# A graph kernel's head scores: head weights held, rows of x1 moving, and the scores turned back

## The diff under test

The hi and lo parts of `wa` are put side by side in one tile `wa_both`. Its 64 columns (hi and lo, each a1 and a2 of 16 heads) are now the stationary side, and turned x1 is the moving side: own rows 256 columns wide, neighbours 384. Four products (all combinations of hi and lo) come of two instructions for each chunk. The results, 64 x 256 and 64 x 384, are copied from PSUM to SBUF (own on VectorE, neighbours on ScalarE) and turned back by five small float32 products with the matrices `heads_own` and `heads_near`, which also add the hi and lo rows. GpSimd makes those matrices early. The features of chunk 1 are moved ahead of the pair scores, and the turning stands behind the features of chunk 0. ScalarE's split of the output weights now stands behind its copy of the neighbour scores.

```diff
-        wa_part = [at(f"wa_{n}", 184 * K + 512 * i, [P, CT, 2 * H], F32R) for i, n in enumerate(("hi", "lo"))]
+        wa_both = at("wa_both", 184 * K, [P, CT, 2, 2 * H], F32R)
...
+        turned_own = at("turned_own", 104 * K, [4 * H, OB * P])
+        turned_near = at("turned_near", 105 * K, [4 * H, (OB + 1) * P])
...
+        ps_own, ps_near = acc[0:4 * H, 4, 0:OB * P], acc[0:4 * H, 3, 0:(OB + 1) * P]
...
+            for n, heads in enumerate((heads_own, heads_near)):
+                nc.gpsimd.tensor_tensor(heads[:], ident[0:4 * H, n * H:(n + 1) * H], ident[0:4 * H, (n + 2) * H:(n + 3) * H], ALU.add).then_inc(heads_made, 1)
...
             for c in range(CT):
                 lead_near(c)
+            act.wait_ge(near_scored, 2)
+            nc.scalar.copy(turned_near[:], ps_near).then_inc(scores_kept, 1)
             lead_out_weights(near)
...
             dve.wait_ge(near_scored, 1)
+            nc.vector.tensor_copy(turned_own[:], ps_own).then_inc(scores_kept, 1)
+            dve.wait_ge(scores_made, 1)
             step = Chain(dve, *near.weigh_step(0))
...
                 pe.wait_ge(rest_ready, OB)
                 pe.wait_ge(wsplit_lo, 2)
-                for b in range(OB):
-                    for c in range(CT):
-                        for n, (t, w) in enumerate(terms(own_hi[b], own_lo[b], *wa_part)):
-                            mm = nc.tensor.matmul(own_s1[:, b, :], t[:, c, :], w[:, c, 0:H], start=(b == 0 and c == 0 and n == 0), stop=False,
-                                                  skip_group_check=True)
+                for c in range(CT):
+                    for n, t in enumerate((own_hi, own_lo)):
+                        mm = nc.tensor.matmul(ps_own, wa_both[:, c, :, :].rearrange("p n h -> p (n h)"), t[:, c, :],
+                                              start=(c == 0 and n == 0), stop=(c == CT - 1 and n == 1))
+                mm.then_inc(near_scored, 1)
...
                 pe.wait_ge(rest_ready, OB + c + 1)
-                for g in range(OB + 1):
-                    group = slice(g * P, (g + 1) * P)
-                    for n, (t, w) in enumerate(terms(near_hi, near_lo, *wa_part)):
-                        mm = nc.tensor.matmul(got_s2[:, g, :], t[:, c, group], w[:, c, H:2 * H], start=False,
-                                              stop=(g == OB and c == CT - 1 and n == 2), skip_group_check=True)
+                for n, t in enumerate((near_hi, near_lo)):
+                    mm = nc.tensor.matmul(ps_near, wa_both[:, c, :, :].rearrange("p n h -> p (n h)"), t[:, c, :],
+                                          start=(c == 0 and n == 0), stop=(c == CT - 1 and n == 1))
                 if c == CT - 1:
                     mm.then_inc(near_scored, 1)
+
+            def turn_scores():
+
+                pe.wait_ge(scores_kept, 2)
+                pe.wait_ge(heads_made, 4)
+                for b in range(OB):
+                    nc.tensor.matmul(own_s1[:, b, :], turned_own[:, b * P:(b + 1) * P], heads_own[:], start=(b == 0), stop=False, skip_group_check=True)
+                for g in range(OB + 1):
+                    mm = nc.tensor.matmul(got_s2[:, g, :], turned_near[:, g * P:(g + 1) * P], heads_near[:], start=False, stop=(g == OB), skip_group_check=True)
+                mm.then_inc(scores_made, 1)
...
             features(0)
+            turn_scores()
+            features(1)
             score_pairs()
-            for c in range(1, CT):
+            for c in range(2, CT):
                 features(c)
```

More of the change, by code:

```diff
@@ L150, in graph_kernel @@
         near_lo = at("near_lo", 46 * K, [P, CT, (OB + 1) * P], F32R)
-        own_hi = [at(f"own_hi{b}", (52 + 4 * b) * K, [P, CT, P], F32R) for b in range(OB)]
-        own_lo = [at(f"own_lo{b}", (54 + 4 * b) * K, [P, CT, P], F32R) for b in range(OB)]
+        own_hi = at("own_hi", 52 * K, [P, CT, OB * P], F32R)
+        own_lo = at("own_lo", 56 * K, [P, CT, OB * P], F32R)
+        turned_own = at("turned_own", 104 * K, [4 * H, OB * P])
+        turned_near = at("turned_near", 105 * K, [4 * H, (OB + 1) * P])
         x1_less = [at(f"x1_less{u}", (60 + 2 * u) * K, [P, D]) for u in range(OB)]
@@ L252, in graph_kernel @@
         rstd = [little(f"rstd{u}", [P, 1], part="tail") for u in range(ROWS)]
+        heads_own = little("heads_own", [4 * H, H])
+        heads_near = little("heads_near", [4 * H, H])
         s1 = little("s1", [P, OB, H], part="second")
@@ L281, in graph_kernel @@
         own_t = [four(3), four(4)]
-        own_s1 = acc[:, 3, 0:OB * H].rearrange("p (b h) -> p b h", h=H)
-        got, got_s2 = [acc[:, b, :] for b in (5, 6, 0)], acc[:, 3, OB * H:(2 * OB + 1) * H].rearrange("p (g h) -> p g h", h=H)
+        ps_own, ps_near = acc[0:4 * H, 4, 0:OB * P], acc[0:4 * H, 3, 0:(OB + 1) * P]
+        own_s1 = acc[:, 1, 0:OB * H].rearrange("p (b h) -> p b h", h=H)
+        got, got_s2 = [acc[:, b, :] for b in (5, 6, 0)], acc[:, 1, OB * H:(2 * OB + 1) * H].rearrange("p (g h) -> p g h", h=H)
         pair_s2 = acc[:, 7, 0:OB * MORE * H].rearrange("p (b k) -> p b k", b=OB)
@@ L337, in graph_kernel @@
         lead_ready, rest_ready, near_scored = sem("lead_ready"), sem("rest_ready"), sem("near_scored")
+        scores_kept, scores_made = sem("scores_kept"), sem("scores_made")
         pair_spread, pair_scored, pair_weighed = sem("pair_spread"), sem("pair_scored"), sem("pair_weighed")
@@ L569, in _ @@
                                     pattern=[[DH, HC]], channel_multiplier=-1).then_inc(heads_made, 1)
+            pool.wait_ge(ident_made, 1)
+            for n, heads in enumerate((heads_own, heads_near)):
+                nc.gpsimd.tensor_tensor(heads[:], ident[0:4 * H, n * H:(n + 1) * H], ident[0:4 * H, (n + 2) * H:(n + 3) * H], ALU.add).then_inc(heads_made, 1)
             pool.wait_ge(root_step, 1)
@@ L723, in _ @@
             nc.scalar.copy(w_part[0][:], w_raw[:]).then_inc(wsplit_hi, 1)
-            nc.scalar.copy(wa_part[0][:], wa[:]).then_inc(wsplit_hi, 1)
+            nc.scalar.copy(wa_both[:, :, 0, :], wa[:]).then_inc(wsplit_hi, 1)
             checks(10)
@@ L758, in lead_own @@
                 act.wait_ge(*near.turned(b + 1))
-                nc.scalar.copy(own_hi[b][:], own_t[b]).then_inc(lead_ready, 1)
+                nc.scalar.copy(own_hi[:, :, b * P:(b + 1) * P], own_t[b]).then_inc(lead_ready, 1)
             def lead_near(c):
@@ L1086, in _ @@
             nc.vector.tensor_tensor(w_part[1][:], w_raw[:], w_part[0][:].bitcast(F32), ALU.subtract).then_inc(wsplit_lo, 1)
-            nc.vector.tensor_tensor(wa_part[1][:], wa[:], wa_part[0][:].bitcast(F32), ALU.subtract).then_inc(wsplit_lo, 1)
+            nc.vector.tensor_tensor(wa_both[:, :, 1, :], wa[:], wa_both[:, :, 0, :].bitcast(F32), ALU.subtract).then_inc(wsplit_lo, 1)
             less_diag(0)
@@ L1163, in rest_own @@
                 dve.wait_ge(lead_ready, b + 1)
-                nc.vector.tensor_tensor(own_lo[b][:], own_t[b], own_hi[b][:].bitcast(F32), ALU.subtract).then_inc(rest_ready, 1)
+                nc.vector.tensor_tensor(own_lo[:, :, b * P:(b + 1) * P], own_t[b], own_hi[:, :, b * P:(b + 1) * P].bitcast(F32), ALU.subtract).then_inc(rest_ready, 1)
             def rest_near(c):
```

## What the kernel has to compute

```python
x = layernorm(x + L0(x, adj, adj))            # 2048 x 512, called x1 in the kernel
# L1:
seq = (x @ W_seq).reshape(N, H, DH)           # H = 16, DH = 32
score1 = einsum('nhd,d->hn', seq, a1)
score2 = einsum('nhd,d->hn', seq, a2)
scores = leaky_relu(score1[:, :, None] + score2[:, None, :], 0.2) + (1 - adj) * MASK_VAL
attn = softmax(scores, axis=-1)
hidden = einsum('hij,jhd->ihd', attn, seq).reshape(N, 512)
x = layernorm(x + elu(hidden @ W_out + b_out))
```

## Where the time went without the edit

| | before |
|---|---|
| measured, median of three (us) | 280.96 |
| the profiled execution's own time (us) | 279.7 |
| its span, slowest core (core 1) (us) | 277.9 |
| spans of the eight cores (us) | 266.7 to 277.9 |
| PE / DVE / ACT / POOL busy (share of the span) | 78% / 63% / 47% / 8% |
| DVE's wait for the neighbour scores (L1188) | 8.0 us |
| DVE's wait for the pair scores (L1203) | 4.3 us |
| own-score product, weight load / product, median | 192 / 256 ns |

### Profiler output for the unedited kernel

The page is one execution under the profiler, slowest core; times in us unless marked ns, Lnnn a source line. Parts: engine busy times, 40 slices in busy tenths (PEclk is TensorE's granted clock), DMA queues, the critical chain, the costliest instruction groups (busy, mean ns, idle before and its releaser), DMA issues.

```text
span 277.9 us, 3083 instructions; the slowest of 8 cores (266.7 to 277.9 us)
## 1 busy us (share of the span) xinstructions
PE 216.6 (78%) x1035; PEld 178.7 (64%) x1035; DVE 174.9 (63%) x380; ACT 130.9 (47%) x241; POOL 23.4 (8%) x48
## 2 busy tenths in 40 slices
PE   0156988898778999998485999999919599995920
PEld 0144766777566888886364888887808499875810
DVE  1438899866997559640839495339397841199380
ACT  1538684779932350831654236435781145006700
POOL 7001010011210000300000001100001100000000
PEclk9997999999999999999886999999977957597995
DMA  4999997899930644498665717887847000005002
GB/s 143 282 324 333 347 323 286 297 259 320 295 121 0 183 131 104 114 286 294 111 179 155 159 67 128 230 284 207 238 82 269 2 0 0 2 0 151 0 13 76
DMA packets 19239, 47.22 MB, mean 170 GB/s; under 512 B 2176, under 2 KB 5264, under 8 KB 16784
## 3 DMA queue, kind: packets, MB, share of 16 engines
q1 hardware_dynamic: 17280, 41.44, 51.8%
q0 software_dynamic: 448, 2.62, 3.1%
q10 hardware_dynamic: 1488, 2.88, 2.9%
HBM read 46.41 MB, written 0.53 MB: 169 GB/s over the span
## 4 chain that ended last, share of the span: by engine, by line
DVE 31%; PE 23%; DMA 22%; ACT 12%; issue 8%; SPq 2%; POOL 0%; POOLq 0%; ACTq 0%; DVEq 0%
DMA t_part<-adj_t 16%; PE acc L1323 7%; PE acc L1337 6%; DMA a_ring<-adj 6%; DVE t_part L962 4%; DVE a_part L966 3%; ACT a_part L673 3%; ACT a_part L671 3%; ACT junk L631 3%; DVE v_lo L856 3%; DVE kept L837 3%; PE acc L1563 2%; DVE top_idx L869 2%; DVE top_val L866 2%; PE acc L1528 2%
## 5 line engine op out<-in xcount | busy, mean ns | idle before, releaser
L1323 PE MATMUL acc<-v_hi,late 128*128 128x512 f32 x112 | 47.1, 421 | 20.1 <-DVE v_lo L856 20.1
L1337 PE MATMUL acc<-v_hi,kept 128*128 128x512 f32 x144 | 57.8, 401 | 0.0
L1337 PE MATMUL acc<-v_lo,kept 128*128 128x512 f32 x144 | 57.0, 396 | 0.0
L671 ACT ACTIVATE a_part<-a_part,exps 128x512 f32<-128x512 f32 (+3 forms) x40 | 26.2, 655 | 57.1 <-DVE a_part L966 56.9
L1323 PE MATMUL acc<-v_lo,late 128*128 128x512 f32 x112 | 45.5, 406 | 0.0
L962 DVE SCALAR_TENSOR_TENSOR t_part<-a_part,t_part 128x512 f32<-128x512 f32 (+3 forms) x40 | 24.2, 605 | 26.4 <-DMA t_part<-adj_t 26.4
L1323 PEld LDWEIGHTS acc<-v_hi,late 128*128 128x128 f32 x112 | 22.2, 198 | 27.5 <-issue 22.9
L1337 PEld LDWEIGHTS acc<-v_hi,kept 128*128 128x128 f32 x144 | 27.7, 193 | 5.8
L1337 PEld LDWEIGHTS acc<-v_lo,kept 128*128 128x128 f32 x144 | 27.6, 192 | 5.7
L631 ACT ACTIVATE junk<-a_ring 128x2048 bf16<-128x2048 f32 x14 | 26.8, 1916 | 5.5 <-DMA a_ring<-adj 5.2
L673 ACT ACTIVATE a_part<-a_part,exps 128x512 f32<-128x512 f32 (+3 forms) x40 | 26.5, 662 | 1.3
(11 more groups left out here) (245 smaller groups left out, 339.2 us busy)
## 6 DMA issues: line engine op xcount, KB each, us to landing
a_ring<-adj SPq DMA_DIRECT2D x14, 1024.0 KB, 7.6
a_part<-adj SPq DMA_DIRECT2D x28, 256.0 KB, 5.6
t_part<-adj_t SPq DMA_DIRECT2D x28, 256.0 KB, 5.8
x_tile<-x SPq DMA_DIRECT2D x16, 256.0 KB, 6.7
own_rows<-adj SPq DMA_DIRECT2D x2, 1024.0 KB, 7.4
w_early<-w_seq SPq DMA_DIRECT2D x1, 1024.0 KB, 12.3
rs_row<-rs_flat SPq DMA_DIRECT2D x1, 1024.0 KB, 7.1
w_raw<-w_seq ACTq DMA_DIRECT2D x1, 1024.0 KB, 16.0
```

Of the source, the lines that this page charges most:

```text
L671: nc.scalar.activation(t, t, ACT.Square, scale=2.0, bias=exps[:, 2:3]).then_inc(squared, 1)
L1323: mm = nc.tensor.matmul(acc[:, j, :], late_cols(k)[:, j, :], v[:, k, :], start=(k == 0 and n == 0), stop=(k == NB - 1 and n == 1))
L1337: mm = nc.tensor.matmul(acc[:, bank, :], kept[:, j, k, :], v[:, k, :], start=(k == 0 and i == 0), stop=(k == NB - 1 and i == 1))
```

## Timing with the edit

Change in run time: -3.0%.

The kernel takes 273.19 us (median of four runs, 270.92 to 274.02) against 280.54 us before, in four runs; the ratio is 0.970, with a 95% interval of 0.961 to 0.979. The ratio leaves out executions in a slower state that the chip falls into whatever the kernel, as the one of 274.02 us was, so it is not quite 273.19 / 280.54. The profiled execution took 272.93 us against 279.7 us, its slowest core 271.1 us against 277.9 us.

The account below looks back on a forecast made before the run. Bound: the TensorE and VectorE chain up to the pair products. Its 14.35 us would become 14.5 at half clock, or 7.6 to 8.5 at full (about 6 us gained); 3.7 us taken as likeliest gave 277.3 us, range 274.6 to 280.6.

Parts of the forecast that it names:

- What bounds the stretch: Chain through TensorE and VectorE at the kernel's end: how early the pair products end counts, and all later work shifts with it.
- The sum at full clock: First score product to last pair product: 2.3 + 2.0 + 0.8 + 2.0 + 0.5 = 7.6 us, against 14.35 us before.
- a wait for the last split of the neighbour rows: In the new score products: brings the full-clock sum from 7.6 to 8.5 us.
- the score products: 8 products of 256 and 8 of 384 columns, by columns 2.3 us at full clock, 4.4 at half.
- each feature block: Two blocks, the second now ahead of the pair products: 2.0 us each at full clock, 4.0 at half.
- the pair products: Four products at the end of the sum: 0.5 us at full clock, 0.9 at half.
- the turning: Five added products on the chain, priced by the four pair products: 0.8 us at full clock, 1.2 at half.
- The clock: With a dense stream replacing thin products, likelier than not up for most of the stretch; at half, 14.5 us, nothing gained.
- a point between the two: Likeliest gain for the whole kernel, taken as 3.7 us.
- The full-clock case: Clock at 1.00 from first score product to last pair product: 7.6 or 8.5 us, about 6 us gained.
- The strongest way to the other side: Clock at half through both feature blocks, copies and turning delay pair products another 1.0 us: 282.0 us; slower by over 1%: 0.06.

## Afterwards

### Why the direction was right and the size wrong

**What bounds the stretch: right.** The prediction took the chain of TensorE's products up to the pair scores as the bound, and held that all later work shifts with it. VectorE's waits for the two sets of scores fell from 8.0 and 4.3 us to 3.6 and 2.2 us, and from the pair scores to the weighting it took 11.07 us before and 11.08 us after. Below, "the stretch" is the time from VectorE's first split of the neighbour rows to its addition behind the pair scores.

**The sum at full clock: near, partly by luck.** From the first score product to the last pair product the prediction added up 7.6 us with the clock at 1.00, and 8.5 us with a wait for the last split of the neighbour rows, so 0.9 us for the wait. It measured 8.64 us on the slowest core (228.05 to 236.69), but not by these terms. The wait cost about 0.2 us, by an estimate: the score products took 2.50 us, where their columns alone had been put at 2.3. The other terms made up for it: each feature block took 2.2 us for 2.0, the pair products 0.6 us for 0.5, and the turning 1.2 us for 0.8 (232.72 to 233.93). The turning was priced by the "four pair products", which are four instructions of two float32 products, while the five turning products are ten instructions.

**The clock: the mechanism was named, its weight was wrong.** This is the step that failed. The prediction gave no gain if the clock stays at half, about 6 us if it stays full, held the second likelier, and then took 3.7 us, a point between the two. The clock was 1.00 through the whole stretch on seven of eight cores; on the last it was 0.95 on the mean, at 0.50 only when the stretch began. The stretch fell from a mean of 14.38 us to 8.70 us; on the slowest cores by 6.21 us, some 0.6 us of them because the clock stood at 0.50 when that stretch began before. The outcome had two cases and the forecast averaged them. The full-clock case, about 6 us, would have given some 275.0 us; the measured 273.19 us lies below even that. On the mean of the eight cores the profiled executions differ by 7.9 us, 2.2 us more than in the stretch: it starts 0.9 us earlier, the end of the output is 1.1 us shorter, and 0.2 us lie between. The cause of these stays open, and they may be chance: the interval of the ratio, 0.961 to 0.979, is a gain of 5.9 to 10.9 us on 280.54, and reaches down almost to the 5.7 us of the stretch.

**The main cause** of the measured 7.35 us (280.54 to 273.19) is that TensorE keeps 2.4 GHz where it had 1.2 GHz. In the kernel before, with its 60 score products kept and only their moved columns repeated, from 16 to 256 and 160, the clock stayed at 1.00 and the stretch fell from a mean of 14.38 us to 9.81 us: 4.6 of the 5.7 us that the change gained there. The work saved is the smaller part, the other 9.81 - 8.70 = 1.1 us. It is a balance: 16 score products and the turning in place of 60 save 9.81 - 7.34 = 2.5 us, where 7.34 us is the stretch with the pair products put back ahead of the second feature block, and that block ahead of them costs 8.70 - 7.34 = 1.4 us.

The reverse also holds. With 60 thrown-away products of 16 columns put ahead of the new scores the clock fell from 1.00 to 0.50 and the stretch grew to 20.1 us; with 60 of 256 columns the clock stayed and it was 15.8 us. The number of instructions could not explain that, since the two kernels have the same.

The Trainium skill, "TensorE: Matmul & The Clock Gate", section "What's actually happening", says that the clock gate is set by how busy TensorE has been recently. This case's trace does not bear that out for busy time as the profile counts it: TensorE was busy for 14.85 of 14.85 us before and its mean granted clock was 0.62. Here the measurement decides.

**The strongest way to the other side**, a clock at half through both feature blocks with the copies and the turning in the way, was put at 282.0 us. It did not occur: the clock stayed at 1.00, and the copies hid behind TensorE's work, the own one (0.41 us on VectorE) behind the last neighbour scores, the other (0.47 us on ScalarE) behind the first feature block.

### What to carry to other kernels

A run of products that each move few columns can cost more than its own time: in the kernel before, the granted clock fell under 60 such products with TensorE never idle, and the nine dense products behind them took 4.04 us instead of 2.08. Read the clock of the stretch behind the thin products before judging what their removal brings, and where the columns are few make the wide operand the moving one; if that isn't possible, moving the same columns several times over can already be the faster way. When a forecast depends on the clock staying or falling, forecast the likelier case and let the range hold the other.

### What the hardware showed that was not expected

Sixteen times the columns cost next to nothing at full clock and saved time in the end. The 60 added products took 9.33 us with 16 columns and 7.24 us with 256. At a clock of 1.00 the thin ones start 0.11 us apart. The wide ones cost 0.118 us each: on core 0, with the clock at 1.00 both with 60 of them and without, the stretch was 15.74 and 8.67 us, and 7.07 / 60 = 0.118. The Trainium skill, "TensorE: Matmul & The Clock Gate", section "LDWEIGHTS (loading the stationary operand)", has the weight load at the number of its columns over 1.2, in ns, an estimate of 107 ns for 128 columns. As the distance from one load to the next the trace agrees with it at a clock of 1.00, by the 0.11 us (a single load is recorded at 0.19 us); at 0.50 it does not, since the loads then started 0.21 us apart. Both stand in the kernel before, core 1:

```profile
231.44 0.19 PEld L1563 LDWEIGHTS acc<-wa_lo,near_hi 128*128 128x128 f32 x1
...
231.56 0.19 PEld L1563 LDWEIGHTS acc<-wa_hi,near_lo 128*128 128x128 f32 x1
...
231.67 0.19 PEld L1563 LDWEIGHTS acc<-wa_hi,near_hi 128*128 128x128 f32 x1
...
237.18 0.33 PEld L1563 LDWEIGHTS acc<-wa_hi,near_hi 128*128 128x128 f32 x1
...
237.39 0.33 PEld L1563 LDWEIGHTS acc<-wa_lo,near_hi 128*128 128x128 f32 x1
...
237.61 0.33 PEld L1563 LDWEIGHTS acc<-wa_hi,near_lo 128*128 128x128 f32 x1
```

In the new order one load of 64 columns serves 256 or 384 moved ones, where before each 16 moved columns wanted a load of 128; what that is worth apart from the clock was not measured alone.

The clock also fell behind a short pause. With the pair products put back ahead of the second feature block, TensorE stood idle for 0.58 us, and on seven of eight cores the clock fell to 0.50 behind the pair products; in the order of the change it stayed at 1.00 there on all eight. Whether the pause did it or the small float32 products around it was not tested.
